# Attention products that sum their float32 blocks first

## What was changed

`attend_order` now depends on the product m too. The first product of a batch (m = 0) keeps its order. Products 1 to 7 of batches above 0 take 5, 6, 7 and then 0, 1, 2, 3, 4. Batch 0 stays as it was. The start and stop flags of a sum follow the first and last block of the order.

```diff
-        def attend_order(b):
-            return [*range(HB), *range(SPLIT, T), *range(HB, SPLIT)] if b else list(range(T))
+        def attend_order(b, m):
+            if b == 0:
+                return list(range(T))
+            if m == 0:
+                return [*range(HB), *range(SPLIT, T), *range(HB, SPLIT)]
+            return [*range(SPLIT, T), *range(SPLIT)]
...
-                z, order = z_block(b, m), attend_order(b)
+                z, order = z_block(b, m), attend_order(b, m)
```

## The program it belongs to

```python
h = jnp.maximum(_layernorm(x, axis=-1), 0.0)      # x: (128, 128, 1024)
x_q = jnp.einsum('dc,bcn->bnd', wq, h)            # wq: (32, 128)
x_k = jnp.einsum('dc,bcn->bdn', wq, h)
attn = jax.nn.softmax(jnp.einsum('bnd,bdm->bnm', x_q, x_k), axis=-1)
attn = attn / (1e-09 + attn.sum(axis=1, keepdims=True))
x_v = jnp.einsum('dc,bcn->bdn', adj, h) + bv[None, :, None]
x_r = jnp.einsum('bdn,bnm->bdm', x_v, attn)       # the attention products
t = jnp.einsum('dc,bcn->bdn', adj, h - x_r) + bt[None, :, None]
t = (t - bn_mean) * rsqrt(bn_var + 1e-5) * gamma + beta   # per channel
return x + h + relu(t)
```

## The kernel as it stood

| | before |
|---|---|
| median of 3 runs (range) | 372.76 us (372.19 to 373.51) |
| the profiled execution | 373.24 us |
| its span, slowest core | 371.5 us |
| spans of the 8 cores | 367.8 to 371.5 us |
| TensorE matmul busy | 352.2 us (95%) |
| VectorE busy | 306.9 us (83%) |
| ScalarE busy | 326.1 us (88%) |
| GpSimd busy | 297.8 us (80%) |
| share of the final chain on TensorE | 92% |

### Profiler output for the unedited kernel

The page is one execution under the profiler, slowest core; times in us unless marked ns, Lnnn a source line. Parts: engine busy times, 40 slices in busy tenths (PEclk is TensorE's granted clock), DMA queues, the critical chain, the costliest instruction groups (busy, mean ns, idle before and its releaser), DMA issues.

```text
span 371.5 us, 9298 instructions; the slowest of 8 cores (367.8 to 371.5 us)
## 1 busy us (share of the span) xinstructions
PE 352.2 (95%) x3639; PEld 289.7 (78%) x3639; DVE 306.9 (83%) x677; ACT 326.1 (88%) x578; POOL 297.8 (80%) x255
## 2 busy tenths in 40 slices
PE   7672999999999999999999999999999999999995
PEld 2231898888888888888888888888888788888894
DVE  2986779889898989989898989989898989887611
ACT  1486889999999999999999999999999999979723
POOL 2354868899898988899898988899898989968701
PEclk9966899999999999999999999999999999999999
DMA  3857432627364461627364371637162340403031
GB/s 84 289 96 175 67 129 25 146 73 122 123 103 139 55 185 12 155 80 123 122 104 140 46 195 11 129 106 122 65 101 86 49 81 2 72 3 58 1 59 58
DMA packets 12573, 35.24 MB, mean 95 GB/s; under 512 B 2032, under 2 KB 4464, under 8 KB 12528
## 3 DMA queue, kind: packets, MB, share of 16 engines
q0 software_dynamic: 4320, 15.73, 27.6%
q1 hardware_dynamic: 8064, 18.81, 15.0%
q10 hardware_dynamic: 144, 0.09, 0.2%
HBM read 8.54 MB, written 24.12 MB: 88 GB/s over the span
## 4 chain that ended last, share of the span: by engine, by line
PE 92%; DVE 4%; DMA 3%; issue 0%; ACT 0%; SPq 0%; DVEq 0%
PE zpsums L372 27%; PE energy L341 15%; PE zpsums L368 9%; PE zpsums L370 9%; PE zpsums L369 9%; PE bank_a L430 4%; PE bank_b L412 2%; PE bank_b L413 2%; PE bank_b L414 2%; PE bank_a L424 2%; PE bank_a L422 2%; PE bank_a L423 2%; DMA first_sb<-in_first 1%; DMA q_sta<-q_mov 1%; PE bank_b L392 1%; PE bank_b L393 1%
## 5 line engine op out<-in xcount | busy, mean ns | idle before, releaser
L563 DVE TENSOR_SCALAR_CACHE_REDUCE energy<-energy,nbeta 128x1024 f32<-128x1024 f32 x126 | 162.2, 1288 | 26.8 <-PE energy L341 25.8
L974 POOL TENSOR_TENSOR prob_pair<-wide,prob_pair 128x1024 bf16<-128x1024 f32 x75 | 162.6, 2176 | 6.9 <-ACT prob_pair L795 4.1
L370 PE MATMUL zpsums<-ut_hi,prob_pair 128*128 128x129 f16 x595 | 112.9, 220 | 0.0
L369 PE MATMUL zpsums<-ut_lo,prob_pair 128*128 128x129 bf16 x595 | 112.9, 219 | 0.0
L368 PE MATMUL zpsums<-ut_hi,prob_pair 128*128 128x129 f16 x595 | 112.9, 221 | 0.0
L372 PE MATMUL zpsums<-ut,prob 128*128 128x129 f32 x762 | 112.8, 284 | 0.0
L372 PEld LDWEIGHTS zpsums<-ut,prob 128*128 128x128 f32 x762 | 95.7, 192 | 0.0
L783 ACT ACTIVATE wide<-energy,nbias_up 128x1024 f32<-128x1024 f32 x75 | 84.5, 1127 | 3.7 <-DVE nbias_up L568 3.2
L341 PE MATMUL energy<-q_mov,q_sta 128*128 128x512 f16 x252 | 75.8, 385 | 7.9 <-DMA q_sta<-q_mov 6.6
L369 PEld LDWEIGHTS zpsums<-ut_lo,prob_pair 128*128 128x128 f16 x595 | 58.5, 98 | 11.3
L368 PEld LDWEIGHTS zpsums<-ut_hi,prob_pair 128*128 128x128 f16 x595 | 57.9, 97 | 10.2
(11 more groups left out here) (153 smaller groups left out, 571.8 us busy)
## 6 DMA issues: line engine op xcount, KB each, us to landing
x_sb<-in_x SPq DMA_DIRECT2D x15, 512.0 KB, 4.1
out_y<-x_sb SPq DMA_DIRECT2D x15, 512.0 KB, 3.1
out_y<-hid POOLq DMA_DIRECT2D x15, 512.0 KB, 6.1
out_y<-act_t POOLq DMA_DIRECT2D x15, 512.0 KB, 5.5
q_sta<-q_mov SPq DMA_DIRECT2D x60, 32.0 KB, 2.2
x_sb<-in_x SPq DMA_DIRECT2D x2, 256.0 KB, 4.8
out_y<-last_y SPq DMA_DIRECT2D x1, 256.0 KB, 2.6
out_y<-last_y SPq DMA_DIRECT2D x2, 128.0 KB, 1.9
```

The source lines that it names most:

```text
L369: pe.matmul(z, hi, ut_lo[:, b % 2, n, :], start=False, stop=False)
L370: mm = pe.matmul(z, lo, ut_hi[:, b % 2, n, :], start=False, stop=(n == last))
L563: lowest = dve.tensor_scalar(e_block(b, k)[:, :], e_block(b, k)[:, :], nbeta[:, :], None, ALU.mult, ALU.min, accum_out=nbias[:, k:k + 1])
L974: pool.tensor_tensor(prob_lo(b, n), wide[:, n, :], prob_hi(b, n), ALU.subtract).then_inc(pool_lo_done, 1)
```

## Expected

The prediction took TensorE to bound the stretch where the change acts. From 372.8 us it took 4.7 for 86 hidden weight loads and added 0.9 for TensorE waits: 369.0 us, range 367.6 to 371.8.

## On the chip

New time over old: 0.9916, so faster.

The changed kernel takes 369.94 us in the median of 5 runs (368.63 to 370.74), against 372.76 us before (now 5 runs too, 372.19 to 373.51). The ratio is 0.9916 with a 95% interval of 0.9894 to 0.9937: 3.1 us less, between 2.3 and 4.0; the medians alone differ by 2.8 us. The profiled execution of the changed kernel took 369.09 us, its slowest core has a span of 367.4 us. Lines move by four: L372 is now a split matmul and the float32 matmul, L372 before, is L376; the transpose L430 is L434.

A forecast was written before the change was run, and what follows sets the result against it.

The forecast's parts named there:

- The count of products: Products whose first float32 weight load becomes hidden: 6 in each of batches 1 to 14 less one, 3 in the last: 86.
- The step from float32 back to split: Inside a product, the change from float32 to split matmuls costs nothing before the change and stays single.
- One reading behind the 55 ns: Two float32 transposes behind a short split matmul at the very end show 327 ns; those behind 512 columns never exceed 273.
- That TensorE's stream sets the time: TensorE, busy every microsecond from 160 to 240 us, bounds that stretch; time taken off its stream comes off the end.
- what comes back: ScalarE, about 0.5 us idle per 20.9 us batch, makes TensorE wait sometimes: about 1 us in all, summed as 0.9.
- The way to a slower kernel: ScalarE already the limit; TensorE waits for freed banks, 0.15 us a batch beyond the gain: 375 us; slower given 0.04.

## Review

### Why the prediction was right

**The main cause is the weight load of the first float32 matmul of a product, which a short matmul ahead of it does not hide.** The change put a long matmul or a float32 one there in 86 products, and the kernel took 369.9 us and not 372.8. In the trace a weight load starts when the matmul ahead of it starts. These are the first float32 load of a run in the kernel before and the two behind it, the first of which starts at 201.49:

```profile
201.38 0.19 PEld L372 LDWEIGHTS zpsums<-ut,prob 128*128 128x128 f32 x1
...
201.49 0.30 PEld L372 LDWEIGHTS zpsums<-ut,prob 128*128 128x128 f32 x2
```

The first load keeps the next from starting for 0.11 us (110 ns by the exact starts), while the 16-bit matmul of 129 columns that covers it gives way after 57 ns. The difference is 53 ns, and TensorE loses 54. (The recorded length of a load, 192 ns in float32 and 97 in 16 bits, overlaps that of the next and is not its cost.) Behind a matmul of 512 columns (216 ns to the next start) or a float32 transpose (109 ns) nothing or at most 3 ns is lost. The change moved the float32 run behind such a matmul in 85 products of the stretch between the first and the last transpose: distances over 140 ns between float32 matmuls fell from 119 to 34 on every core, and the sum of the float32 distances by 4.61 us, 54 ns for each. With the float32 blocks put last, which also leaves one change of type in a product but puts a short matmul ahead of them, the kernel took as long as before (373.7 us for both, ratio 1.0001, interval 0.9981 to 1.0020). With two of the three float32 blocks of a product each behind a split one, 242 such steps and not 119, it took 379.5 us.

The Trainium skill gives a like reason on its page "TensorE: Matmul & The Clock Gate", sections "LDWEIGHTS (loading the stationary operand)" and "Weight-path perf modes — Fast Weight Load (FWL) and DoubleRow": a load of P columns takes P / 1.2 ns, and the fast way, about twice as quick, is open to 128 weight columns of any type but float32. By that page 128 float32 columns would take some 107 ns and 16-bit ones about half, an estimate. The trace agrees: the load behind a first float32 load starts 110 ns after it, and 16-bit products, each with a load of its own, follow each other at 57 ns.

**The count of products** was predicted as 86 and the size as 55 ns: 4.7 us. Both held: the trace has 85 in the stretch and the last product of the kernel behind it, at 54 ns each. It was also predicted that the load is hidden for products 1 to 5 and 7 and stays exposed at product 6, which comes directly behind another one. The 34 exposed loads that remain bear that out: 15 first products, whose order did not change, 14 of product 6, and 5 at the end where products follow each other. The step from float32 back to split was put at nothing, and it costs nothing: 109 ns, as between two float32 transposes.

**One reading behind the 55 ns was wrong.** The float32 transpose that shows 327 ns at the very end was taken to stand behind a short split matmul. TensorE had been idle for 0.91 us before it:

```profile
367.57 0.44 PE L430 MATMUL bank_b<-ident,zt 128*128 128x128 f32 x2 [0.91 <-ACT zt L909]
```

So it says nothing about a short matmul ahead. The conclusion rested on the float32 matmuls of the products as well, and those bear it.

**That TensorE's stream sets the time** held. The stretch fell by 2.8 to 3.0 us on every core, and the kernel by 3.1 (2.3 to 4.0).

**The term that was mis-sized is what comes back.** The prediction said that ScalarE, busy 38.9 of 40 us, would make TensorE wait for about 0.9 us in all. Given back were about 1.7 us (4.61 less 2.95), most of it in a place that the prediction took to be free of waits, since the table of waits has none of TensorE there. TensorE waits in the first product of a batch, before block 4, for the low part of `ut`. Before the change that cost some 33 ns in each of 12 batches, after it some 139: 1.28 us more. TensorE gets there about 0.1 us earlier against the data than before. VectorE makes this low part in 1.16 us, held up by a GpSimd instruction that runs beside it; with that GpSimd instruction halved it took 0.67, the wait was gone and the stretch 1.7 us shorter. With only the wait put 0.11 us later the stretch was 1.4 us shorter, though ScalarE waited as before for the inverse of the column sum (3.2 us in 12 times).

ScalarE is not out of this: VectorE starts the low part 0.03 us after ScalarE has ended the high part (203.82 and 203.85 us in the changed kernel), and the GpSimd instruction beside it had waited 0.46 us for ScalarE. So ScalarE's schedule decides when both start, and GpSimd's instruction how long the second takes. Whether an earlier ScalarE would have removed the wait was not run. ScalarE directly makes TensorE wait long only once, in the last batch, where a step between starts grew from 151 to 395 ns: 0.24 us. The remaining 0.14 us is a balance of small changes, the largest of them 0.40 us in 595 steps behind the first matmul of a split block (58.7 to 59.4 ns); their cause is not known.

So 369.0 us was forecast and 369.9 measured. The gain was sized right and for the right reason; what comes back was forecast at about half its size and laid to ScalarE's load alone. The way to a slower kernel, ScalarE as the limit already, did not occur: ScalarE rose to 39.1 to 39.2 us of 40 in the middle of the kernel and TensorE's period still fell.

### What to carry to other kernels

Where 16-bit and float32 matmuls share a stream with small moving sides, count the steps from a short 16-bit matmul to a float32 one: each cost 54 ns here, at a granted clock of 1.00. Order the sum so that the float32 blocks follow a long matmul; the opposite step, from float32 to 16 bits, was free.

A TensorE that is busy all the time by the profile may still wait. Matmul records overlap by 0.16 us here, so waits of up to that length show only in the distances between starts: compare one with its neighbours of the same form. A gain on an engine runs into the next small wait; look for instructions whose time differs from what their size asks for, here 1.16 us for 129 columns and 0.67 for 516.

### What the runs showed of the hardware

I had not expected how long VectorE is held up by GpSimd. The `scalar_tensor_tensor` of 129 columns with two SBUF inputs took 285 ns at its fastest in the changed kernel, near the end, where GpSimd makes no more `hid_lo`; 1156 ns on average beside a GpSimd subtraction of 512 columns (1.16 us); 665 ns beside one of 256 columns (0.67 us). It ended about 0.15 us after the GpSimd instruction each time. The row of the changed kernel from 320 to 360 us:

```profile
L614 DVE SCALAR_TENSOR_TENSOR ut_lo<-ut,ut_hi x4: 285/479/669, 326.0 to 347.6; 128x516 bf16<-128x516 f32 x2, 128x129 bf16<-128x129 f32 x2
```

The hold goes both ways in the trace of the changed kernel. The `ut_lo` of 516 columns starts 0.16 us ahead of a GpSimd addition of 512 columns (into `ut`) and takes 0.67 us; that addition then takes 1.41 us, where the same one takes 1.05 us beside a VectorE pass over the energies. So beside each form of `ut_lo` it was the instruction that started second that took longer. No run changed the order of starting alone.

The Trainium skill, page "GPSIMD Engine Reference", in the table of its section "1. Specifications", says that GpSimd's SBUF interfaces are shared with VectorE and that VectorE instructions with two SBUF inputs contend for them. The trace agrees, and the page has no figure for it.
